# A transformer layer on eight cores: score operands gathered inside SBUF, two heads in one 128-row product, inputs laid out ahead

## The chip, the cores and the metric

The kernel runs on all 8 cores of one Trainium2 chip. Each core works alone on two of the 16 samples. The metric is the device time in microseconds (us) of the slowest core. Engines are named as in the profile: PE is TensorE, DVE is VectorE, ACT is ScalarE, POOL is GpSimd, and SP is the engine that only issues transfers.

## The reference

x has 16 samples of 512 tokens and 128 channels. The layer is attention and a mixture of experts, each with a residual and a layer norm behind it.

```python
q, k, v = split(x @ Wqkv + bqkv)          # 16 heads of 8 channels
q, k = rope(q), rope(k)
scores = q @ k.T * 8 ** -0.5              # causal, 512 x 512 for each head
out = softmax(scores) @ v
x = layernorm(x + out @ Wproj + bproj)
# router: softmax over 16 experts, 2 of 4 groups, then 4 experts
y = sum over experts of (silu(x @ w1[e]) * (x @ w3[e])) @ w2[e] * weight[e]
z = (silu(x @ ws1) * (x @ ws3)) @ ws2     # shared expert
x = layernorm(x + y + z)
```

## The kernel before, in words

A core has B = 2 samples, each with G = 4 groups of 4 heads: 8 attention groups, numbered j.

**Exact scores from bf16.** A head has only 8 channels. Each rotated query and key is split into three bf16 parts (`split_add`, `split_rest`, `split_last`, lines 472 to 491, with the rounding on ACT in `round_part`, line 715), and the products of the parts are summed in one matmul: the 9 combinations of 3 query parts and 3 key parts, 8 channels each, are 72 rows of contraction (`KROWS`). Three more rows hold the negative of the row maximum, so that the exponential needs no second pass. The operand tiles `qs` and `ks` have four slots, one for each group of a sample, so sample 1 writes over sample 0.

**How the rows are formed.** The parts stand in channel order. SP writes them to DRAM (`bounce_part`, line 568: 6 transfers of 128 KB for each sample) and reads them back repeated (`load_group`, line 575, for queries; `load_keys`, line 546, for keys; 288 KB each for a group). For sample 0 the keys are issued by ACT (line 745), for sample 1 by SP, group by group, after the group before in that slot has been scored.

**The opening.** SP loads x, an identity, the weights, the biases, the rotation tables, all in their given layouts (lines 556 to 566). PE transposes x. DVE reorders the weights into "plain" and "turned" copies (`spread`, line 1093). x and the weights are split in a high and a low half (`product`, line 856: three matmuls). Five products for each sample (q, turned q, k, turned k, v) follow. DVE adds the bias and multiplies by cosine or sine (`rope`, line 1118).

**The two passes over the scores.** `score_first` (line 951) computes the scores by query rows in 11 units for each group, into PSUM banks. `reduce_first` (line 1155) adds the mask on DVE and takes each row's maximum. POOL splits the maxima in three bf16 parts (`split_max`, line 658), PE turns them (item "m"), ACT copies them into `mrows` (`copy_mrows`, line 785) and sends them by a transfer into the last rows of `qs` (`load_mrows`, line 791). `score_second` (line 977) then computes the scores by key rows in 5 units for each group, ACT takes the exponential, POOL clears what is above the diagonal (`causal`, line 649), and PE multiplies by v (`weigh`, line 998).

**What sets the order.** Everything is in a fixed order, in tables: `FIRST_ENDS` says how many first units are done by each slot (5 slots for each group, first units two groups ahead), `ITEM_AT_SLOT` when PE does the small jobs that share one PSUM bank, `SIDE_AT_SLOT` when DVE does norms and the router. Engines are in order, so one that waits holds back all behind it. On POOL `split_max(0)` is followed by the addition of the projection's bias to x (`xb`, line 676) and then by the loop over slots, where `split_max(1)` comes first. On PE the job "m" of group 1 stands at the end of slot (0, 1), ahead of `score_second(0, 2)`.

**The weights of the experts** are loaded by SP after the parts of sample 1 (line 607, 8 transfers). After the attention comes a stretch with hidden layers (`hidden`, `down`), which the change touches only through the buffers in which some intermediate results lie.

Of the kernel before, what the change touches and what calls it, by code (L numbers as in the profile page):

```python
# [24 lines left out]
ALU = mybir.AluOpType  # L25
# [8 lines left out]
P = 128  # L34
# [8 lines left out]
KROWS = SPLIT * SPLIT * D  # L43
MROW = P - SPLIT
# [13 lines left out]
BF16_MINUS_ONES = float(np.uint32(0xBF80BF80).view(np.float32))  # L58
# [23 lines left out]
C_END = C_LESS + NGRP * NGRP  # L82


def constants():

    c = np.zeros((P, C_END), np.float32)
    c[:, C_ID:C_ID + P] = np.eye(P, dtype=np.float32)
    inv_freq = (np.float32(1.0) / np.float32(10000.0) ** (np.arange(0, D, 2, dtype=np.float32) / np.float32(D)))
    freqs = np.arange(T, dtype=np.float32)[None, :] * inv_freq.astype(np.float32)[:, None]  # L90
    channel_d = (np.arange(P) // HG) % D
    c[:, C_COS:C_COS + T] = np.cos(freqs)[channel_d // 2]
    c[:, C_SIN:C_SIN + T] = np.sin(freqs)[channel_d // 2]
    c[:, C_LESS - P:C_LESS] = np.triu(np.full((P, P), MASKED, np.float32), 1)
    c[:, C_LESS:C_END] = np.tril(np.ones((NGRP, NGRP), np.float32), -1).reshape(1, -1)
    return c
# [84 lines left out]
WARM = (6, 2, 1, 26)  # L181
# [4 lines left out]
WEIGHT_LOADS = 8  # L186
# [55 lines left out]
def layer_kernel(nc, x, wqkv, bqkv, wproj, bproj, gate_w, w1, w2, w3, ws1, ws2, ws3, consts, out):  # L242
    with ExitStack() as ctx:
# [3 lines left out]
        def sem(name):  # L247
# [6 lines left out]
        bcol = sb("bcol", [P, 4])  # L254
# [3 lines left out]
        gwrow = sb("gwrow", [NEXP, E])  # L258
        gwt = sb("gwt", [P, NEXP])
        less = sb("less", [P, C_END - C_LESS])  # L260
# [15 lines left out]
        qs = sb("qs", [P, G, HG * T], BF16)  # L276
        ks = sb("ks", [P, G, HG * T], BF16)

        sh = first_sh + [rows[:, g, half * 2 * T:half * 2 * T + 2 * T].bitcast(F32)
                         for rows in (qs, ks) for g in range(G) for half in range(HG // 2)]  # L280
# [3 lines left out]
        mparts = sb("mparts", [P, SPLIT, HG * TT], BF16)  # L284
        mrest = sb("mrest", [P, HG * TT])
# [30 lines left out]
        with ExitStack() as ctx_early:  # L316
            def early(name, shape, dt=F32):
                return ctx_early.enter_context(nc.sbuf_tensor(name, shape, dt))

            x_in = [early(f"x_in{b}", [P, TT, E]) for b in range(B)]  # L320
            brow = early("brow", [2, E])
            brope = early("brope", [2, 2, P])
            cos = early("cos", [P, T])
            sin = early("sin", [P, T])
            wraw = early("wraw", [P, 3 * E])
            wrope = early("wrope", [P, 4, P])
            wropeh = early("wropeh", [P, 4, P], F32R)
            wropel = early("wropel", [P, 4, P], F32R)
# [7 lines left out]
            parts = early("parts", [P, 2, SPLIT, T], BF16)  # L336
# [12 lines left out]
        bounce_q = nc.dram_tensor("bounce_q", [B, G, SPLIT, D, HG * T], BF16, kind="Internal").ap()  # L349
        bounce_c = nc.dram_tensor("bounce_c", [B, NEXP, T], F32, kind="Internal").ap()  # L350
        bounce_k = nc.dram_tensor("bounce_k", [B, G, D, SPLIT, HG * T], BF16, kind="Internal").ap()

# [5 lines left out]
        OPENING_BANK = {"q": psA[0][:, :], "qr": psA[1][:, :], "k": psB[0][:, 0:T], "kr": psB[0][:, T:2 * T],  # L360
                        "v": psB[1][:, 0:T]}
        OPENING_ORDER = list(OPENING_BANK)
        psBias = psB[1][:, T:2 * T]
        XT_BANK = [psM, psO]
# [5 lines left out]
        x_loaded = [sem(f"x_loaded{b}") for b in range(B)]  # L370
        ident_loaded = sem("ident_loaded")
        wqkv_loaded = sem("wqkv_loaded")
        brow_loaded = sem("brow_loaded")
        rows_loaded = sem("rows_loaded")
        tables_loaded = sem("tables_loaded")
        weights_loaded = sem("weights_loaded")
        brope_ready = sem("brope_ready")
        wrope_split = sem("wrope_split")
        biases_turned = sem("biases_turned")
        biases_ready = sem("biases_ready")  # L380
        gate_turned = sem("gate_turned")
        gate_ready = sem("gate_ready")
# [3 lines left out]
        ks_set = sem("ks_set")  # L386
        v_ones = sem("v_ones")
        psO_clear = sem("psO_clear")
        opening_own = sem("opening_own")
        xt_turned = sem("xt_turned")  # L390
        xth_ready = sem("xth_ready")
        xtl_ready = sem("xtl_ready")
        xt_ready = sem("xt_ready")
        opening_product = sem("opening_product")
        v_ready = sem("v_ready")
# [4 lines left out]
        bounced = [sem(f"bounced_{side}") for side in "qk"]  # L400
        qk_loaded = [sem(f"qk_loaded{g}") for g in range(G)]
# [61 lines left out]
        def rope_views(at, given):  # L463


            return (at[:, 0, :].rearrange("p (g d h) -> p g h d", g=G, d=D),
                    at[:, 1, :].rearrange("p (g d two h) -> p g h d two", g=G, d=D // 2, two=2),
                    given.rearrange("p (g h d) -> p g h d", g=G, h=HG),
                    given.rearrange("p (g h d two) -> p g h d two", g=G, h=HG, two=2))


# [9 lines left out]
        def split_rest(engine, ops, b, side):  # L481
            engine.wait_ge(part_ready[side][0], b + 1)
            if b:
                engine.wait_ge(part_ready[side][2], b)
            ops.tensor_tensor(rest[:, side, :], roped[:, side, :], parts[:, side, 0, :],  # L485
                              ALU.subtract).then_inc(rest_ready[side], 1)

        def split_last(engine, ops, b, side):
            engine.wait_ge(part_ready[side][1], b + 1)
            ops.tensor_tensor(parts[:, side, 2, :], rest[:, side, :], parts[:, side, 1, :],  # L490
                              ALU.subtract).then_inc(part_ready[side][2], 1)

# [51 lines left out]
        def load_keys(engine, b, g):  # L546

            rows = bounce_k[b, g].rearrange("d s n -> (d s) n")
            for a in range(SPLIT):
                engine.dma_start(ks[a * SPLIT * D:(a + 1) * SPLIT * D, g, :], rows).then_inc(qk_loaded[g], 16)  # L550

# [3 lines left out]
        def _(sp):  # L555
            sp.dma_start(x_in[0][:, :, :], xv[0]).then_inc(x_loaded[0], 16)
            sp.dma_start(identf[:, :], consts[:, C_ID:C_ID + P]).then_inc(ident_loaded, 16)
            sp.dma_start(wraw[:, :], wqkv).then_inc(wqkv_loaded, 16)
            sp.dma_start(brow[:, :], bqkv[0:2 * E].rearrange("(a n) -> a n", a=2)).then_inc(brow_loaded, 16)
            sp.dma_start(x_in[1][:, :, :], xv[1]).then_inc(x_loaded[1], 16)  # L560
            sp.dma_start(cos[:, :], consts[:, C_COS:C_COS + T]).then_inc(tables_loaded, 16)
            sp.dma_start(sin[:, :], consts[:, C_SIN:C_SIN + T]).then_inc(tables_loaded, 16)
            sp.dma_start(bv[:, :], bqkv[2 * E:3 * E].rearrange("(a n) -> a n", a=1).broadcast_to([P, E])).then_inc(rows_loaded, 16)
            sp.dma_start(mask[:, :], consts[:, C_MASK:C_LESS]).then_inc(rows_loaded, 16)
            sp.dma_start(bp[:, :], bproj.rearrange("(a n) -> a n", a=1).broadcast_to([P, E])).then_inc(rows_loaded, 16)
            sp.dma_start(gwrow[:, :], gate_w).then_inc(rows_loaded, 16)

            def bounce_part(b, side, n):

                sp.wait_ge(part_ready[side][n], b + 1)  # L570
                rows = (bounce_q[b, :, n, :, :].rearrange("g d (h t) -> g (d h) t", h=HG) if side == 0
                        else bounce_k[b, :, :, n, :].rearrange("g d (h t) -> (g d) h t", h=HG))
                sp.dma_start(rows, parts[:, side, n, :]).then_inc(bounced[side], 16)

            def load_group(b, g):

                sp.wait_ge(bounced[0], 16 * SPLIT * (b + 1))
                if b == 0:

                    sp.wait_ge(qs_clear, 1 + g // 2)  # L580
                else:

                    sp.wait_ge(b_scored, UNITS * (g + 1))
                rows = bounce_q[b, g].rearrange("s (d a) n -> (s d) a n", a=1).broadcast_to([SPLIT * D, SPLIT, HG * T])
                sp.dma_start(qs[0:KROWS, g, :], rows).then_inc(qk_loaded[g], 16)
                if b:
                    sp.wait_ge(bounced[1], 16 * SPLIT * (b + 1))
                    load_keys(sp, b, g)

            for n in range(SPLIT):  # L590
                bounce_part(0, 0, n)
                bounce_part(0, 1, n)
            for g in range(G):
                load_group(0, g)
            for side in range(2):
                for n in range(SPLIT):
                    bounce_part(1, side, n)
            for dst, src in (
                (wp[:, :], wproj),
                (less[:, :], consts[:, C_LESS:C_END]),  # L600
                (raw[0][:, 0:NEXP * INTER].rearrange("d (e i) -> d e i", e=NEXP), w1.rearrange("e d i -> d e i")),
                (raw[1][:, 0:NEXP * INTER].rearrange("d (e i) -> d e i", e=NEXP), w3.rearrange("e d i -> d e i")),
                (w2s[:, 0:NCH * E].rearrange("p (c d) -> p c d", c=NCH),
                 w2.rearrange("e i d -> (e i) d").rearrange("(c p) d -> p c d", p=P)),
                (raw[0][:, NCH * P:], ws1), (raw[1][:, NCH * P:], ws3), (w2s[:, NCH * P:], ws2),
            ):
                sp.dma_start(dst, src).then_inc(weights_loaded, 16)
            for g in range(G):
                load_group(1, g)
# [17 lines left out]
        def _(pool):  # L627
# [3 lines left out]
            nc.gpsimd.memset(ks[64:96, :, :].bitcast(F32), 0.0)  # L631
# [763 lines left out]
```

## Time and profile before

| | |
|---|---|
| median of 3 runs | 188.32 us (187.56 to 188.78) |
| profiled execution | 189.3 us, span of its slowest core (core 1) 187.6 us |
| spans of the 8 cores | 181.7 to 187.6 us |
| busy in the span: PE, DVE, POOL, ACT | 148.4, 130.6, 80.4, 77.6 us |
| transfers | 14.91 MB, 14963 packets |

Spans are measured from the first to the last instruction of a core; 1.7 us of the profiled execution lie outside. A busy share is a mean over the whole span, in which the opening, the eight attention groups and the expert stretch have different limits. Times in the rows are from the start of the span of core 1.

### The profile page before, as it was taken

The numbers are of one execution on the slowest core, as the hardware profiler recorded it, in microseconds if no ns is written. First come the engines' busy times: TensorE is split into PE (matmuls) and PEld (weight loads), VectorE is DVE, ScalarE is ACT, GpSimd is POOL, SyncE is SP. The second block draws the span as 40 slices with busy tenths as digits, with TensorE's granted clock in tenths as the row PEclk, the third lists the DMA queues.
The fourth block names the chain that finished last, engine by engine and source line by source line (L and its number), as shares of the span: only waits on it lengthen the run. The fifth ranks groups of instructions, "written<-read, shape, count | busy, mean of one in ns | idle before, by whom it ended". The sixth has DMA issues, their size and how long they took to land.

```text
span 187.6 us, 2734 instructions; the slowest of 8 cores (181.7 to 187.6 us)
## 1 busy us (share of the span) xinstructions
PE 148.4 (79%) x846; PEld 76.8 (41%) x846; DVE 130.6 (70%) x469; ACT 77.6 (41%) x110; POOL 80.4 (43%) x152
## 2 busy tenths in 40 slices
PE   6399930944798999898999999889978999971930
PEld 2178510311343343333334534548645667531300
DVE  4579830799479889989899962825984965375173
ACT  2135001110444996374855697664228333210111
POOL 8806602745053499534442456402508500235600
PEclk9969996575559999999999999999999999999685
DMA  4821447777903140405000000016920002891011
GB/s 92 202 72 37 127 93 172 184 202 185 231 11 102 28 114 21 125 5 122 8 3 0 4 3 3 0 32 159 221 46 0 0 2 34 189 209 29 0 56 56
DMA packets 14963, 14.91 MB, mean 80 GB/s; under 512 B 5682, under 2 KB 11332, under 8 KB 14948
## 3 DMA queue, kind: packets, MB, share of 16 engines
q1 hardware_dynamic: 14108, 13.46, 30.1%
q10 hardware_dynamic: 840, 1.28, 3.3%
q8 instruction: 7, 0.11, 0.2%
q14 instruction: 8, 0.07, 0.1%
HBM read 12.47 MB, written 2.16 MB: 78 GB/s over the span
## 4 chain that ended last, share of the span: by engine, by line
PE 36%; DVE 27%; issue 14%; DMA 11%; POOL 4%; ACT 4%; ACTq 1%; SPq 0%; POOLq 0%; DVEq 0%
DVE psA L1166 8%; PE psA L972 8%; PE psB L994 8%; PE psO L1013 7%; DMA ks<-bounce_k 4%; PE psO L1065 4%; POOL scratch L544 3%; DMA wraw<-in_L_attn_Wqkv 3%; DMA qs<-mrows 3%; PE psM L864 2%; DMA bounce_k<-parts 2%; DVE psB L1166 2%; PE psM L869 2%; DVE mx L1166 2%; DVE small L518 1%
## 5 line engine op out<-in xcount | busy, mean ns | idle before, releaser
L1166 DVE CUSTOM_DVE_ANT_0 psA<-psA,mask 128x384 f32<-128x384 f32 (+3 forms) x113 | 53.2, 520 | 16.5 <-PE psA L972 15.7
L820 ACT ACTIVATE probs<-psB 128x1024 f32<-128x1024 f32 x40 | 40.7, 1028 | 24.4 <-PE psB L994 24.3
L972 PE MATMUL psA<-ks,qs 125*128 125x384 bf16 (+3 forms) x113 | 30.8, 340 | 12.3 <-DMA ks<-bounce_k 7.9
L650 POOL TENSOR_SCALAR_AFFINE_SELECT probs<-probs 128x256 f32<-128x256 f32 (+2 forms) x72 | 25.9, 383 | 27.1 <-ACT probs L820 27.1
L994 PE MATMUL psB<-qs,ks 128*128 128x512 bf16 (+3 forms) x128 | 26.2, 321 | 1.9 <-DMA qs<-mrows 1.9
L1065 PE MATMUL psO<-scratch,w2s 128*128 128x512 f32 x34 | 18.7, 656 | 6.3 <-POOL scratch L544 4.0
L972 PEld LDWEIGHTS psA<-ks,qs 125*128 125x128 bf16 x113 | 9.8, 104 | 33.3 <-DVE mx L1166 18.0
L1013 PE MATMUL psO<-probs,v 128*9 128x512 f32 (+3 forms) x256 | 22.7, 435 | 0.0
L1166 DVE DVE_READ_ACCUMULATOR2_ANT mx<- 128x1 f32 x128 | 18.1, 142 | 0.0
L994 PEld LDWEIGHTS psB<-qs,ks 128*128 128x128 bf16 x128 | 11.7, 103 | 11.4 <-issue 3.2
L839 ACT ACTIVATE scratch<-psB 128x512 f32<-128x512 f32 x12 | 7.2, 600 | 15.6 <-PE psB L860 15.4
L544 POOL TENSOR_TENSOR scratch<-ks,probs 128x512 f32<-128x512 f32 x3 | 4.8, 1609 | 18.7 <-DMA probs<-bounce_c 18.7
L1065 PEld LDWEIGHTS psO<-scratch,w2s 128*128 128x128 f32 x34 | 6.8, 206 | 12.3 <-POOL scratch L544 4.8
L544 POOL TENSOR_TENSOR scratch<-qs,probs 128x512 f32<-128x512 f32 x6 | 8.0, 1351 | 4.8 <-DMA probs<-bounce_c 2.7
L721 ACT CAST parts<-roped 128x512 bf16<-128x512 f32 x4 | 2.5, 619 | 17.5 <-issue 12.0
L485 POOL TENSOR_TENSOR rest<-roped,parts 128x512 f32<-128x512 f32 x3 | 3.5, 1159 | 11.0 <-ACT parts L721 11.0
L544 DVE TENSOR_TENSOR scratch<-ks,probs 128x512 f32<-128x512 f32 x5 | 4.3, 898 | 5.0 <-DMA probs<-bounce_c 5.0
L858 PE MATMUL psB<-xh,w1h 128*128 128x512 f32 x12 | 7.5, 624 | 0.0
L1013 PEld LDWEIGHTS psO<-probs,v 128*9 128x9 f32 x256 | 4.1, 88 | 7.3 <-issue 7.1
L1166 DVE CUSTOM_DVE_ANT_0 psB<-psB,mask 128x512 f32<-128x512 f32 (+3 forms) x15 | 6.9, 529 | 0.0
L662 POOL CAST mparts<-mx 128x16 bf16<-128x16 f32 x8 | 1.6, 196 | 11.4 <-DVE mx L1166 11.4
L839 ACT ACTIVATE scratch<-psA 128x512 f32<-128x512 f32 x6 | 3.6, 598 | 6.3 <-PE psA L860 6.2
(182 smaller groups left out, 269.5 us busy)
## 6 DMA issues: line engine op xcount, KB each, us to landing
probs<-bounce_c SPq DMA_DIRECT2D x4, 640.0 KB, 10.1
qs<-bounce_q SPq DMA_DIRECT2D x8, 288.0 KB
ks<-bounce_k ACTq DMA_DIRECT2D x12, 96.0 KB
ks<-bounce_k SPq DMA_DIRECT2D x12, 96.0 KB
scratch<-in_L_ffn_w SPq DMA_DIRECT2D x2, 512.0 KB, 7.4
probs<-bounce_c SPq DMA_DIRECT2D x4, 256.0 KB, 6.0
bounce_q<-parts SPq DMA_DIRECT2D x6, 128.0 KB
bounce_k<-parts SPq DMA_DIRECT2D x6, 128.0 KB, 4.0
```

The costliest lines, as they stand in the source:

```text
L544: ops.tensor_tensor(a[m % A_BUFS], sh[m], chosen[b][:, ch, :], ALU.mult).then_inc(a_ready[m in WEIGHT_ON_VECTOR], 1)
L650: return nc.gpsimd.affine_select(out=ap, in_=ap, compare_op=ALU.is_ge, fill=0.0, base=0, pattern=[[0, heads], [1, P]], channel_multiplier=-1)
L820: nc.scalar.activation(probs[:, j % 2, u, :], psB[(UNITS * j + u) % 2][:, :], ACT.Exp, scale=SCALE).then_inc(exp_done, 1)
L839: nc.scalar.activation(s[n % S_BUFS], hidden_bank(n, 0), ACT.Silu).then_inc(silu_ready, 1)
L858: nc.tensor.matmul(dst, weights_h, right_h, start=start, stop=False)
L864: last = nc.tensor.transpose(bank[:, P * t:P * t + P], source[t], identf[:, :])
L869: last = nc.tensor.matmul(dst[:, width * t:width * t + width], left[:, P * t:P * t + P], right, start=True, stop=True)
L972: last = nc.tensor.matmul(bank[:, width * i:width * i + width], qs[0:MROW, g, T * h + P * qt:T * h + P * qt + P], ks[0:MROW, g, T * h:T * ...
L994: last = nc.tensor.matmul(psB[n % 2][:, col:col + T - P * kt], ks[:, g, at + P * kt:at + P * kt + P], qs[:, g, at + P * kt:at + T], start= ...
L1013: last = nc.tensor.matmul(psO[32 * h:32 * h + VCOLS, P * kt:T], v[j // G][:, kt, HG * (j % G) + h, :], probs[:, j % 2, unit, at:at + T - P ...
L1065: nc.tensor.matmul(psO[:, :], w2s[:, at], hidden_values(m), start=first, stop=last).then_inc(y_added, 1)
L1166: last = nc.vector.tensor_tensor_reduce(out=scores_at, in0=scores_at, in1=mask[:, T - width:T], scale=1.0, scalar=MASKED, op0=ALU.add, op1 ...
```

## The change

**Host side.** The inputs come in the layouts that the core needs: x also transposed (`xt_in`), the columns of Wqkv already in plain and turned order with the biases as four extra columns (`wqk_in`), the gate weights transposed, the expert weights as one row per partition. The sign of the turned channels is in the sine table. PE's transposes of x, DVE's `spread`, the turned biases and the turned gate weights go away; so do the `WARM` matmuls between them (6, 2, 1 and 26 become 8 and 12).

**Rows of the operands.** `qs` and `kz` exist once for each sample. A channel's partition is 64 i + 8 d + 2 g + a, for channel d of head 4 g + 2 a + i. A row set is formed by transfers from `parts` straight into the operand tile, without DRAM. Six combinations of parts are kept (`COMBOS`) instead of nine. For each sample there are 6 transfers of 128 KB for queries, 12 of 64 KB for keys, and 2 small ones with minus ones.

**Two heads in 128 partitions.** A product contracts all 128 partitions, where the queries of head i = 0 lie in the lower and of head i = 1 in the upper 64. `kz` holds for each i a copy of the keys with the other half at zero. The number and the shapes of the score matmuls stay as they are, except that `score_first` contracts 128 rows instead of 125.

**Clears.** DVE clears `qs[0]`. POOL clears `kz[0]` at the start (4096 f32 values in each of 128 partitions), and, after its split work of sample 0, `qs[1]` (2048 values) and `kz[1]` (4096), and only then fills `v[0]` and `v[1]` with ones.

**Order.** On SP: the maxima's rows move from ACT's queue to SP's, as two transfers for each group, with group 0's behind all the row transfers of sample 1. The loads of x in its plain layout (`xb`) and of the projection's bias move from the start to behind these. The loads of w1 and w3 move ahead of the row transfers of sample 1. `score_first` of a sample waits for all its rows at once.

```diff
+COMBOS = ((0, 0), (0, 1), (0, 2), (1, 0), (1, 1), (2, 0))
+MSLOT = len(COMBOS)
-WARM = (6, 2, 1, 26)
+WARM = (8, 12)
-        qs = sb("qs", [P, G, HG * T], BF16)
-        ks = sb("ks", [P, G, HG * T], BF16)
+        qs = [sb(f"qs{b}", [P, G, 2, T], BF16) for b in range(B)]
+        kz = [sb(f"kz{b}", [P, 2, G, 2, T], BF16) for b in range(B)]
...
+        QK_LOADS = 16 * (MSLOT + 2 * MSLOT + 2)
+        def load_queries(engine, b, part):
+            engine.wait_ge(part_ready[0][part], b + 1)
+            engine.wait_ge(qs_clear, b + 1)
+            for combo, (of_q, _) in enumerate(COMBOS):
+                if of_q == part:
+                    engine.dma_start(qs[b][combo:P:8, :, :, :], parts[:, b, 0, part, :]).then_inc(qk_loaded[b], 16)
+        def load_keys(engine, b, part):
+            engine.wait_ge(part_ready[1][part], b + 1)
+            engine.wait_ge(kz_clear, b + 1)
+            for combo, (_, of_k) in enumerate(COMBOS):
+                if of_k == part:
+                    for i in range(2):
+                        engine.dma_start(kz[b][64 * i + combo:64 * i + 64:8, i, :, :, :],
+                                         parts[64 * i:64 * i + 64, b, 1, part, :]).then_inc(qk_loaded[b], 16)
...
         def _(sp):
+            sp.dma_start(xt[0][:, :], xt_in[0]).then_inc(xt_loaded[0], 16)
+            sp.dma_start(cos[:, :], consts[:, C_COS:C_COS + T]).then_inc(cos_loaded, 16)
+            sp.dma_start(sin[:, :], consts[:, C_SIN:C_SIN + T]).then_inc(sin_loaded, 16)
+            sp.dma_start(xt[1][:, :], xt_in[1]).then_inc(xt_loaded[1], 16)
+            load_minus_ones(sp, 0)
+            sp.dma_start(mask[:, :], consts[:, C_MASK:C_LESS]).then_inc(mask_loaded, 16)
+            load_queries(sp, 0, 0)
+            load_keys(sp, 0, 0)
+            load_queries(sp, 0, 1)
+            load_queries(sp, 0, 2)
+            sp.dma_start(bv[:, :], ...).then_inc(rows_loaded, 16)
+            for n, source in enumerate((w1_in, w3_in)):
+                sp.dma_start(raw[n], source).then_inc(raw_loaded, 16)
+            load_minus_ones(sp, 1)
+            for part in range(SPLIT):
+                load_queries(sp, 1, part)
+                load_keys(sp, 1, part)
+            def load_mrows(j):
+                sp.wait_ge(item_free, item_no("m", j))
+                half = SPLIT * 2 * TT
+                for i in range(2):
+                    sp.dma_start(qs[j // G][64 * i + MSLOT:64 * i + 8 * SPLIT:8, j % G, :, :],
+                                 mrows[half * i:half * i + half, :]).then_inc(mrows_loaded, 16)
+            load_mrows(0)
+            for b in range(B):
+                sp.dma_start(xb[b][:, :, :], xv[b]).then_inc(x_loaded, 16)
+            sp.dma_start(bp[:, :], bproj...).then_inc(rows_loaded, 16)
+            sp.dma_start(wp...); gwt; less; w2s
+            for j in range(1, NG):
+                load_mrows(j)
...
         def _(pool):
+            clear(kz[0]...).then_inc(kz_clear, 1)
+            split_rest_last(0, 0)
             pool.wait_ge(ident_loaded, 16)
             nc.gpsimd.tensor_copy(identb[:, :], identf[:, :]).then_inc(identb_ready, 1)
+            clear(qs[1]...).then_inc(qs_clear, 1)
+            clear(kz[1]...).then_inc(kz_clear, 1)
+            for b in range(B):
+                nc.gpsimd.memset(v[b][:, :, :, :], 1.0).then_inc(v_ones, 1)
             for side in range(2):
+                split_add(pool, nc.gpsimd, 1, side)
+                split_rest_last(1, side)
...
             split_max(0)
+            pool.wait_ge(x_loaded, 16 * B)
+            pool.wait_ge(rows_loaded, 16 * 2)
             for b in range(B):
+                nc.gpsimd.tensor_tensor(xb[b][:, :, :], xb[b][:, :, :], bp..., ALU.add).then_inc(xb_ready, 1)
...
         def _(act):
+            act.dma_start(wqk[:, 0:2 * P], ...); wqk[:, 2 * P:]; wv; identf
+            high_x_in(0); high_wqk(0); high_wqk(1); high_x_in(1)
             for n in range(2):
                 for side in range(2):
                     round_part(0, side, n)
+            load_keys(act, 0, 1)
+            load_keys(act, 0, 2)
...
         def _(dve):
+            low_x_in(0); low_wqk(0); low_wqk(1); low_x_in(1)
+            rope(0, q), rope(0, qr), split_add(0, 0), rope(0, k), rope(0, kr), split_add(0, 1)
+            rope(1, q), split_rest(0, 1), rope(1, qr), split_last(0, 1), rope(1, k), rope(1, kr)
+            for b in range(B):
+                values(b)
...
             def score_first(j, unit):
-                if unit == 0:
-                    pe.wait_ge(qk_loaded[g], 16 * (1 + SPLIT) * (b + 1))
+                if unit == 0 and g == 0:
+                    pe.wait_ge(qk_loaded[b], QK_LOADS)
...
-                                            qs[0:MROW, g, T * h + P * qt:T * h + P * qt + P], ks[0:MROW, g, T * h:T * h + width],
+                                            qs[b][:, g, h // 2, P * qt:P * qt + P], kz[b][:, h % 2, g, h // 2, 0:width],
```

## Rows read from the trace of the kernel before

**Rows 1.** The page's 40 slices of the span, 4.69 us each, in tenths.

```profile
PE   6399930944798999898999999889978999971930
PEclk9969996575559999999999999999999999999685
DMA  4821447777903140405000000016920002891011
```

**Rows 2.** The chain that ended last, in order: start us, us, what.

```profile
19.82 4.51 DMA bounce_k<-parts
...
25.68 7.39 DMA ks<-bounce_k
...
42.98 4.75 DMA qs<-mrows
...
47.78 1.03 PE psB L994 x3
```

**Rows 3.** Stretches: us, busy of five engines, PEclk, DMA share, GB/s last.

```profile
2.00:6.00 4.00, 3.52 (x11) 1.45 (x9) 1.50 (x2) 0.46 (x2) 3.96 (x2) 1.00 0.77 184
6.00:12.00 6.00, 2.98 (x11) 2.20 (x11) 4.75 (x13) 1.34 (x4) 2.88 (x2) 0.78 0.63 160
20.00:23.00 3.00, 3.00 (x15) 1.37 (x14) 2.52 (x5) 0.00 (x0) 1.72 (x2) 1.00 0.55 149
26.00:33.00 7.00, 0.00 (x0) 0.00 (x0) 0.00 (x0) 1.10 (x2) 1.15 (x1) 0.77 0.75 170
```

**Rows 4.** Timeline of DVE to 34 us: start us, us, instruction, [idle before].

```profile
11.29 0.69 DVE L1107 TENSOR_TENSOR xtl<-psO,xth 128x512 fp32r<-128x512 f32 x1 [0.62 <-ACT xth L725]
12.54 0.75 DVE L1126 SCALAR_TENSOR_TENSOR rope_cos<-psA,bcol,cos 128x512 f32<-128x512 f32 x1 [0.56 <-PE psA L860]
15.49 0.69 DVE L478 TENSOR_TENSOR roped<-rope_cos,rope_sin 128x512 f32<-128x512 f32 x1
16.87 1.02 DVE L485 TENSOR_TENSOR rest<-roped,parts 128x512 f32<-128x512 f32 x1
18.57 1.21 DVE L490 TENSOR_TENSOR parts<-rest,parts 128x512 bf16<-128x512 f32 x1
33.76 0.70 DVE L1166 CUSTOM_DVE_ANT_0 psA<-psA,mask 128x512 f32<-128x512 f32 x1 [8.57 <-PE psA L972]
```

**Rows 5.** Timeline of POOL, same columns.

```profile
0.79 3.50 POOL L631 MEMSET ks<- 32x4096 f32 x1 [0.29 <-POOLq L1384]
19.17 0.76 POOL L644 CAST identb<-identf 128x128 bf16<-128x128 f32 x1
19.88 0.58 POOL L645 MEMSET v<- 128x576 f32 x1
34.32 1.27 POOL L478 TENSOR_TENSOR roped<-rope_cos,rope_sin 128x512 f32<-128x512 f32 x1
36.32 1.15 POOL L485 TENSOR_TENSOR rest<-roped,parts 128x512 f32<-128x512 f32 x1 [0.73 <-ACT parts L721]
38.20 1.15 POOL L490 TENSOR_TENSOR parts<-rest,parts 128x512 bf16<-128x512 f32 x1 [0.73 <-ACT parts L721]
41.18 0.20 POOL L662 CAST mparts<-mx 128x16 bf16<-128x16 f32 x1 [1.83 <-DVE mx L1166]
42.19 2.48 POOL L676 TENSOR_TENSOR xb<-x_in,bp 128x512 f32<-128x512 f32 x2
```

**Rows 6.** Transfers being issued (their time on the issuing queue) and the PE turn of group 1's maxima.

```profile
19.82 0.54 SPq L573 DMA_DIRECT2D bounce_k<-parts  x1
57.75 1.50 SPq L550 DMA_DIRECT2D ks<-bounce_k  x3
52.41 0.29 PE L888 MATMUL psM<-identb,mparts 128*48 128x128 bf16 x1
109.28 0.73 ACTq L797 DMA_DIRECT2D qs<-mrows  x1
111.76 0.60 PE L994 MATMUL psB<-qs,ks 128*128 128x512 bf16 x3
```

More of the change, by code:

```diff
@@ L335, in layer_kernel @@
             rest = early("rest", [P, 2, T])
-            parts = early("parts", [P, 2, SPLIT, T], BF16)
+            parts = early("parts", [P, B, 2, SPLIT, T], BF16)
         r = sb("r", [P, TT, E])
@@ L568, in bounce_part @@
[L568 to L607, printed above, removed]
@@ L883, in item @@
                     pe.wait_ge(item_free, no - 1)
+                else:
+                    pe.wait_ge(v_ready, 1)
                 if name == "m":
@@ L1133, in values @@
+                dve.wait_ge(rows_loaded, 16)
                 dve.wait_ge(v_ones, b + 1)
[L1134 to L1140 removed]
+                for half in range(2):
+                    last = nc.vector.tensor_tensor(
+                        v[b][:, 2 * half:2 * half + 2, :, 0:D],
+                        OPENING_BANK[b]["v"][:, 2 * P * half:2 * P * half + 2 * P].rearrange("p (t h d) -> p t h d", t=2, d=D),
+                        bv[:, :].rearrange("p (a h d) -> p a h d", a=1, d=D).broadcast_to([P, 2, H, D]), ALU.add)
@@ L1141, in _ @@
+                last.then_inc(v_ready, 1)
+            for name in ("q", "qr"):
+                rope(0, name)
+            split_add(dve, nc.vector, 0, 0)
+            for name in ("k", "kr"):
                 rope(0, name)
             split_add(dve, nc.vector, 0, 1)
-            values(0)
+            rope(1, "q")
             split_rest(dve, nc.vector, 0, 1)
-            rope(1, "q")
+            rope(1, "qr")
             split_last(dve, nc.vector, 0, 1)
-            for name in ("qr", "k", "kr"):
+            for name in ("k", "kr"):
@@ L1376, with laid_out, rows @@
         "L0_ffn_w1", "L0_ffn_w2", "L0_ffn_w3", "L0_ffn_ws1", "L0_ffn_ws2", "L0_ffn_ws3"]
+def laid_out(given):
+    wqkv, bqkv = given["L0_attn_Wqkv"], given["L0_attn_bqkv"]
+    straight = channels()
+    pairs = straight ^ 1
+    takes = [straight, pairs, E + straight, E + pairs]
+    def rows(name, shared):
+        return np.concatenate([given[name].transpose(1, 0, 2).reshape(E, NEXP * INTER), given[shared]], axis=1)
+    w2 = np.concatenate([given["L0_ffn_w2"].reshape(NEXP * INTER, E), given["L0_ffn_ws2"]], axis=0)
+    return dict(
+        in_wqk=np.concatenate([wqkv[:, take] for take in takes] + [bqkv[take][:, None] for take in takes], axis=1),
+        in_wv=wqkv[:, 2 * E:],
+        in_bqkv=bqkv,
+        in_wproj=given["L0_attn_Wproj"],
+        in_bproj=given["L0_attn_bproj"],
+        in_gate_w=given["L0_ffn_gate_w"].T,
+        in_w1=rows("L0_ffn_w1", "L0_ffn_ws1"),
+        in_w3=rows("L0_ffn_w3", "L0_ffn_ws3"),
+        in_w2=w2.reshape(NC1, P, E).transpose(1, 0, 2).reshape(P, NC1 * E),
+        in_constants=constants(),
+    )
 def kernel(**inputs):
```

329 lines of the change are left out of this document (133 added, 196 removed).

## The prediction

> **What bounds the kernel now.** I read the page's slices first, then the chain of waits in order of time, then the timelines of DVE, POOL and the issuing queues at the places where the chain is a transfer.
>
> In the slices [rows 1] PE is busy nine tenths or so from the 11th slice to the end of the attention, but it is nearly empty in the 6th and 7th (23 to 33 us), while the DMA row there stands at 7. Its clock falls to 0.5 to 0.7 in the slices behind. The chain says what that hole is [rows 2]: the last bounce write takes 4.5 us, the read back of keys 7.4 us, and later the maxima's rows of group 0 take 4.75 us to land, at 47.73. The second scores start at 47.78. From there on the chain runs through PE, DVE and ACT, with no transfer of the row operands in it. So the change can win only ahead of 47.78 in the old time, and I ask when each of two events comes: the first `reduce_first` (33.76, [rows 4]) and the first `score_second` (47.78, [rows 2]).
>
> **The opening products.** The new order on DVE is split x0, split both weight halves, split x1, and only then the first rope. So x1 transposed, the fourth 256 KB load of SP beside 389 KB on ACT's queue, sets the start: 1.41 MB. Before, loads moved at 184 GB/s from 2 to 6 us and at 160 GB/s from 6 to 12 [rows 3], which gives 0.74 MB by 6.0 and the rest by 10.2. As the new rows are longer (2 KB against 512 B for x) I allow down to 8.5 and take 9.2. ACT's cast (0.6) and DVE's 0.69 [rows 4] make 10.5, against 12.54 for the first rope now [rows 4]. PE's transposes and `spread` are gone, but most of what they took is spent waiting for that load. The first products are done by about 8.5 and hide under it.
>
> DVE then has rope at 0.75, add at 0.69, rest at 1.02, last at 1.21 [rows 4] in the order of the diff: q part 0 of sample 0 is rounded by 13.3, k part 0 by 15.5, q part 2 by 17.4 (POOL), k part 2 by 18.6. Before, the last part was there at 19.8 [rows 4]. So 1.2 us.
>
> **Rows of sample 0.** The issues take 0.54 us for 128 KB and 0.5 us for a smaller one [rows 6]; SP has 9 of them after 13.3 and a wait for k part 0, and is through at 19.7, ACT at 19.9. The data are 6 x 128 KB + 12 x 64 KB = 1.57 MB, against 2.3 MB read after 0.79 MB written before. The trace has no transfer from SBUF to SBUF. Its nearest rows are the bounce writes, of the same 1 KB pieces out of SBUF: 149 GB/s at a DMA share of 0.55; and the read back, 170 GB/s at a share of 0.75 [rows 3]. The upper bound is 149/0.55 = 270 GB/s, a lower one the 149 itself. That is 5.8 to 10.5 us; as issues spread over 6 us and leave gaps I take 9.5, nearest to the read back. From 13.9: 23.4, and 1.5 us to land (a small transfer takes 111.76 - 109.28 = 2.5 us from issue to use, 0.73 of it the issue [rows 6]): 25.0.
>
> **POOL sets the first reduction.** Behind its split of sample 0 (to 17.4) stand the identity cast 0.76, the clear of `qs[1]` (half of 3.5, so 1.75), the clear of `kz[1]` 3.5 and two fills at 0.58 [rows 5]: 24.8. DVE's `values` wait for the fills, 1.4 us for both, then it clears a bank, 0.5: 26.5. So the first reduction comes at 26.5 instead of 33.76, by this wait and not by the rows, and its 11 units of group 0, 33.76 to 41.0, end at 33.7.
>
> **The maxima of group 0.** POOL's split of sample 1 is twice (1.27 + 1.15 + 1.15) plus four gaps for ACT of 0.73 [rows 5], less where they overlap: 9.8, from 24.8 to 34.6. Then `split_max(0)` takes 42.2 - 41.2 = 1.0 [rows 5]: 35.6, and ACT has `mrows` at 36.2. Before, that was 42.95. But SP is still issuing: k part 0 of sample 1 is ready at 31.5, six issues to 34.3, then 2 + 4 + 1 + 2 more with k part 2 waiting for 34.6, to 38.4. Two maxima transfers at up to 0.73 each [rows 6] end at 39.8. The queue has data too: sample 0 to 23.4, 1.18 MB of w1 and w3 at 190 GB/s (between the 184 and what I allow for long rows) to 29.6, q part 0 to 31.5, and the other 1.18 MB of sample 1 in 7.2 us to 38.7 or a little later. So the rows land at 41.8, not 47.73: **-6.0 us**. Before, 4.75 us of it were a wait behind the weights; here the place behind sample 1 costs as much.
>
> At this point a rule of the Trainium skill bears ("DMA: Bandwidth & Descriptors", in "Why a DMA increments its semaphore by 16 and not by 1"): a transfer uses the largest number of engines up to 16 that divides the slowest dimension of both sides. The read back has 72 and 24 rows, hence 12 engines, and the share of 0.75 agrees. By that rule each key transfer, with 8 rows at the destination, has 8 engines. At the 170/12 = 14 GB/s of an engine, keys move at 113 GB/s and a sample's rows take 7.0 + 3.5 = 10.4 us, and the maxima land about 1 us later than by my sum.
>
> **What takes some of it back.** x in its plain layout and the projection's bias, 576 KB, are now issued behind the maxima, 39.8 to 41.1. POOL waits for them directly behind `split_max(0)`, ahead of `split_max(1)`. Before they had long been there. They land 3.2 us after their issue starts at 180 GB/s, plus 1.5: 44.5. Then 2.48 for the additions [rows 5] and 1.0 for the maxima: 48.0, and PE's turn of them is held until then. Now it comes 52.41 - 47.78 = 4.6 us after the first second scores [rows 6, 2], which would be 46.4. PE is in order, and the second scores and the next first units stand behind it, so PE and DVE both stop: 1.6 us by these figures. Of the parts the landing is the least sure, as data of sample 1 may still be in the queue: **+2.1**, with bounds 0 (loads 2 us faster) and 4.
>
> **The loop.** The score matmuls keep count and shape. ACT loses 8 issues of 0.73, but they lie under the exponential that runs beside them; SP issues two transfers instead, a little earlier. 0, bounds -0.5 and +0.5. The clears of `kz[0]` and `qs[0]` lie where such clears lay. WARM matmuls fill idle PE. The expert stretch is unchanged, and its loads have more time than before.
>
> **Sum.** 189.3 - 6.0 + 2.1 = 185.4 for the profiled execution. The median shown is 1.0 below that execution, so I forecast 184.4 in its terms.
>
> **Rivals.**
> - *The row transfers are slow, and it ends slower.* Place: the queue between 13.9 and the maxima of group 0, which must pass 3.14 MB of rows and 1.24 MB of weights and bias. It decides from the point where the maxima land after 47.8 - 2.1 = 45.7, that is 29.8 us for all, 6.5 of them for the weights: below 3.14/23.3 = 135 GB/s. The 149 row is near, but with the engines only half busy; the 170 row speaks against. At 110 GB/s the maxima land at 50.9: 189.5 + 4.0, about 192 to 193. Chance 0.17. By the Trainium skill's rule above it would be a little likelier.
> - *POOL's wait for x costs nothing, and the queue is fast* (270 GB/s when full, x and bias landed by 42): the maxima at 40.8 by the issues, no stall: 181. With `low_x_in(1)` early as well: 180. Chance 0.18.
> - *The gain is lost in the slow clock.* The clock was at half in the 11th and 12th slices, around the first second scores [rows 1]. If the idle PE between 38 and 48 keeps it low 5 us longer, three second scores take 1.03 us instead of 0.60 [rows 2, 6], and PE's work of such 5 us lasts 2 to 2.5 us more: 187. For it: both waits are now close together. Chance 0.13.
> - *The rows do not matter*, since the loop is paced by something with a time of its own. Nothing in the chain of waits behind 47.78 supports it. Chance 0.04: 188.
> - Forecast: 184.4, 182 to 186.5, chance 0.48.
>
> **Numbers.** The range of 8 in 10 goes from 179.8 (the fast rival) to 189.5 (part of the slow one). A measurement can tell about 1% from no change, which is 1.9 us. Faster by more than that takes the forecast nearly whole (0.46) and the fast rival (0.18): 0.64. Within 1%: the clock and the indifferent rival, some of the slow one: 0.20. Slower: 0.16.
>
> **What would show it.** First reduction at 26 to 27, its wait ended by `v` (POOL's fills); the maxima of group 0 landed at 41 to 42; POOL idle before line `xb` and PE idle ahead of the turn of group 1's maxima by 1.5 to 3 us; from there to the end the same 135 us as now. Wrong would be: first scores after 30 (slow rows), or a first reduction released by the rows rather than POOL, or a loop of other length than before.

## The result and the profile after

The change made the kernel slower: 193.44 us (median of 4 runs, 193.14 to 194.22) against 187.94 us, a ratio of 1.029 (95% interval 1.024 to 1.035). The ratios here and below leave out slow runs (a die at a lower clock, or a run over 1.5% above the fastest of its kernel), while the medians count every run. The profiled execution took 194.2 us, its slowest core 192.5 us from first to last instruction, against 189.3 and 187.6 before. So the span grew by 4.9 us. The forecast was a gain of 3.9 (188.3 to 184.4).

The page after, its slices of 4.81 us each, in tenths:

```profile
PE   7687055548019999898999999969979899973930
PEclk9999755855555999999999999999999999997596
DMA  6704674435810000000000000006930002890011
```

The empty stretch of [rows 1] in the 6th and 7th slices is shorter (now it is the 5th, with three half full ones behind it), but there is a new one in the 11th and 12th (48 to 58 us), with the DMA row at 8 and then 1, and the clock at 0.5 from the 9th to the 13th. The chain of waits of after names it (start us, us, what):

```profile
31.24 0.64 SPq L498
...
40.40 0.59 SPq L498
41.05 0.78 SPq L586
...
44.88 8.18 DMA bp<-in_bproj
53.19 2.48 POOL xb L668 x2
57.08 0.97 PE psB L954 x3
```

The chain no longer waits on a DRAM bounce. From 31.24 it is SP alone, which issues 15 row transfers of sample 1 one behind the other and at 41.05 the maxima's rows (the lines left out are nearly all such issues). Then it waits on the load of the projection's bias. The timeline of after shows the whole of it (start us, us, instruction, [idle before <- what ended it]):

```profile
25.55 1.03 PE L932 MATMUL psA<-kz,qs 128*128 128x512 bf16 x2 [7.74 <-DMA kz<-parts]
28.07 0.76 DVE L1087 TENSOR_TENSOR v<-psM,bv 128x256 f32<-128x256 f32 x2 [8.78 <-DMA bv<-in_bqkv]
41.05 1.55 SPq L586 DMA_DIRECT2D qs<-mrows  x2
43.74 1.04 PE L954 MATMUL psB<-qs,kz 128*128 128x512 bf16 x3 [1.58 <-DMA qs<-mrows]
53.19 2.48 POOL L668 TENSOR_TENSOR xb<-xb,bp 128x512 f32<-128x512 f32 x2 [14.71 <-DMA bp<-in_bproj]
56.80 0.27 PE L866 MATMUL psM<-identb,mparts 128*48 128x128 bf16 x1 [8.38 <-POOL mparts L659]
58.51 0.70 DVE L1122 CUSTOM_DVE_ANT_0 psA<-psA,mask 128x512 f32<-128x512 f32 x1 [9.29 <-PE psA L932]
```

The reader is to see a line of engines, each stopped by the one ahead: POOL stands 14.7 us until the bias has landed, adds it, splits the maxima of group 1, then PE turns them after 8.4 us of waiting, and DVE has its next unit after 9.3 us.

Three differences between the slowest cores give the whole of the 4.9 us. The first second scores (43.74 against 47.78 in [rows 2]) come 4.0 us earlier. From there to PE's turn of group 1's maxima it is 13.1 us against 52.41 - 47.78 = 4.6 [rows 2, 6]: +8.4. From that turn to the end it is 192.5 - 56.8 = 135.7 against 187.6 - 52.4 = 135.2: +0.5. -4.0 + 8.4 + 0.5 = 4.9.

### The profile page after: what moved, and what is told of

It reads as the page before. It is cut to its first block, busy times and chain, and to the rows that moved or that the text cites. A ratio compares the mean times of both kernels' runs of the same rounds, so it can differ in the third digit from the quotient of the medians.

```text
span 192.5 us, 2667 instructions; the slowest of 8 cores (184.9 to 192.5 us)
## 1 busy us (share of the span) xinstructions
PE 144.9 (75%) x820; PEld 73.2 (38%) x820; DVE 126.4 (66%) x462; ACT 77.2 (40%) x108; POOL 80.2 (42%) x152
## 4 chain that ended last, share of the span: by engine, by line
PE 33%; DVE 19%; issue 16%; POOL 11%; DMA 8%; SPq 7%; ACT 4%; ACTq 0%; POOLq 0%; DVEq 0%
PE psA L932 7%; PE psB L954 7%; PE psO L974 7%; DVE psA L1122 5%; PE psO L1026 4%; DMA bp<-in_bproj 4%; SPq L498 4%; DMA xt<-in_xt 4%; POOL scratch L557 3%; PE psM L839 2%; PE psM L844 2%; POOL kz L621 2%; POOL roped L465 1%; POOL xb L668 1%; POOL rest L472 1%
## 5 line engine op out<-in xcount | busy, mean ns | idle before, releaser
L1122 DVE CUSTOM_DVE_ANT_0 psA<-psA,mask 128x384 f32<-128x384 f32 (+3 forms) x113 | 53.1, 519 | 16.2 <-PE psA L932 15.0
L932 PE MATMUL psA<-kz,qs 128*128 128x384 bf16 (+3 forms) x113 | 31.7, 347 | 14.8 <-DMA kz<-parts 7.7
L641 POOL TENSOR_SCALAR_AFFINE_SELECT probs<-probs 128x256 f32<-128x256 f32 (+2 forms) x72 | 25.9, 383 | 27.2 <-ACT probs L799 27.2
L954 PE MATMUL psB<-qs,kz 128*128 128x512 bf16 (+3 forms) x128 | 26.3, 322 | 1.6 <-DMA qs<-mrows 1.6
L932 PEld LDWEIGHTS psA<-kz,qs 128*128 128x128 bf16 x113 | 9.8, 104 | 36.7 <-DVE mx L1122 24.0
L557 POOL TENSOR_TENSOR scratch<-kz,probs 128x512 f32<-128x512 f32 x6 | 9.1, 1517 | 18.9 <-DMA probs<-bounce_c 17.9
L954 PEld LDWEIGHTS psB<-qs,kz 128*128 128x128 bf16 x128 | 11.8, 104 | 11.3 <-issue 3.4
L866 PE MATMUL psM<-identb,mparts 128*48 128x128 bf16 x8 | 1.9, 239 | 10.2 <-POOL mparts L659 10.2
L777 ACT COPY mrows<-psM 48x128 bf16<-48x128 bf16 x8 | 2.1, 259 | 17.0 <-PE psM L866 16.9
L668 POOL TENSOR_TENSOR xb<-xb,bp 128x512 f32<-128x512 f32 x2 | 2.5, 1260 | 14.7 <-DMA bp<-in_bproj 14.7
L472 POOL TENSOR_TENSOR rest<-roped,parts 128x512 f32<-128x512 f32 x3 | 3.5, 1156 | 10.5 <-ACT parts L724 10.5
L893 PE MATMUL psB<-probs 128*128 128x512 bf16 x20 | 6.3, 480 | 1.2 <-DVE probs L1048 1.2
L621 POOL MEMSET kz<- 128x4096 f32 x2 | 7.0, 3508 | 0.3 <-POOLq L1365 0.3
```

Of the source, the lines that this page charges most:

```text
L557: ops.tensor_tensor(a[m % A_BUFS], sh[m], chosen[b][:, ch, :], ALU.mult).then_inc(a_ready[m in WEIGHT_ON_VECTOR], 1)
L621: return nc.gpsimd.memset(tile, 0.0)
L641: return nc.gpsimd.affine_select(out=ap, in_=ap, compare_op=ALU.is_ge, fill=0.0, base=0, pattern=[[0, heads], [1, P]], channel_multiplier=-1)
L932: last = nc.tensor.matmul(bank[:, width * i:width * i + width], qs[b][:, g, h // 2, P * qt:P * qt + P], kz[b][:, h % 2, g, h // 2, 0:width ...
L954: last = nc.tensor.matmul(psB[n % 2][:, col:col + T - P * kt], kz[b][:, h % 2, g, h // 2, P * kt:P * kt + P], qs[b][:, g, h // 2, P * kt:T ...
L1122: last = nc.vector.tensor_tensor_reduce(out=scores_at, in0=scores_at, in1=mask[:, T - width:T], scale=1.0, scalar=MASKED, op0=ALU.add, op1 ...
```

## The experiments

Each is an edit of the kernel after; the ratios are against the kernel before on the same chip.

**1. POOL's order alone.** The transfers stay where they are.

```diff
-            pool.wait_ge(x_loaded, 16 * B); pool.wait_ge(rows_loaded, 16 * 2)
-            for b in range(B): ... xb[b] = xb[b] + bp       # behind split_max(0)
+                    if (j, u) in ((3, 0), (4, 0)):          # in POOL's loop, same waits
+                        ... xb[j - 3] = xb[j - 3] + bp
```

> Only POOL's order changes: the addition of the projection's bias to x moves from directly behind split_max(0) to slots (3, 0) and (4, 0). All transfers stay. Theory A (POOL's wait for x and the bias, 14.7 us in the trace of after, holds the maxima of group 1 and with them PE): PE's turn of group 1's maxima comes 4.6 us after the first second scores, as before the change, instead of 13 us; total 193.4 - 8.4 = 185.0 (184 to 186), faster than before the change by 1 to 2%. Theory B (the slow transfers themselves, or the low clock, hold the loop): the wait moves to the rows of group 1's maxima, which stand behind x, the bias and w2 on SP's queue, and the total stays above 190.

Measured: 186.78 us, ratio 0.990 (0.984 to 0.996). One move on one engine turns the loss into a gain of 1%, so the mechanism of theory A holds: POOL's place in line was the stop, and PE's turn came 4.6 us after the first second scores (48.65 against 44.02). The total is 1.8 us over the 185.0 of A and outside its 184 to 186. The wait that theory B named is there, though its total (over 190) is refuted:

```profile
44.02 1.03 PE L954 MATMUL psB<-qs,kz 128*128 128x512 bf16 x3 [1.40 <-DMA qs<-mrows]
54.63 0.90 PE L954 MATMUL psB<-qs,kz 128*128 128x512 bf16 x3 [1.60 <-DMA qs<-mrows]
```

The second line is the start of group 1: with the stop gone, the rows of its maxima, queued behind x, the bias and w2, are the next to be late, by 1.6 us on this core, the slowest (0 to 0.6 on the others).

**2. The bias as 128 rows.** In the kernel one row of 512 bytes in DRAM is read into 128 partitions.

```diff
-            sp.dma_start(bp[:, :], bproj.rearrange("(a n) -> a n", a=1).broadcast_to([P, E]))
+            sp.dma_start(bp[:, :], bproj)
-        in_bproj=given["L0_attn_bproj"],
+        in_bproj=np.tile(given["L0_attn_bproj"][None, :], (P, 1)),
```

> Only the source of the projection's bias changes: 128 rows in DRAM, one per partition, instead of one 512-byte row read 128 times. Place and order stay. Theory C (reading one row 128 times is what makes this transfer land 8.2 us after its issue): it lands 3 to 5 us earlier, POOL's wait ends near 49, total 189 to 190. Theory D (all transfers of all cores in this stretch share something, and the bias only stands last among those waited for): landing within 1 us of after's, total 193 to 194.

Measured: 188.92 us, ratio 1.002 (0.998 to 1.005): 4.5 us less than after, with the same number of bytes in the same place of the same queue. Theory C holds for the total. The list of transfers gives name, queue, count, KB and the time from issue to landing. After:

```profile
xb<-in_x SPq DMA_DIRECT2D x2, 256.0 KB, 4.2
bp<-in_bproj SPq DMA_DIRECT2D x1, 64.0 KB, 8.2
wp<-in_wproj SPq DMA_DIRECT2D x1, 64.0 KB, 7.1
```

and with 128 rows:

```profile
xb<-in_x SPq DMA_DIRECT2D x2, 256.0 KB, 3.9
bp<-in_bproj SPq DMA_DIRECT2D x1, 64.0 KB, 3.7
wp<-in_wproj SPq DMA_DIRECT2D x1, 64.0 KB, 2.6
```

These are the slowest cores of each. It is not only the bias: what stands behind it in the queue was as late (wp 7.1 against 2.6). A stretch of the trace shows the engines held (us, busy of five engines, PEclk, DMA share, GB/s). After:

```profile
48.00:52.00 4.00, 0.42 (x1) 0.00 (x0) 1.22 (x4) 0.00 (x0) 0.00 (x0) 0.50 0.88 32
```

and with 128 rows:

```profile
48.00:52.00 4.00, 1.18 (x2) 0.17 (x2) 1.97 (x6) 0.35 (x1) 2.87 (x5) 0.50 0.49 157
```

After, the DMA engines are 88% busy with 32 GB/s. By core the bias took 3.7 to 8.8 us to land in the profiled execution of after, and 3.3 to 3.7 with 128 rows. So the single row is not slow on every core. Where it took 3.7 to 4.3 us, the spans are the shortest, 184.9 to 185.9; where it took 7.0 to 8.8, they are 189.3 to 192.5. The eighth core breaks the order (4.7 us, span 189.6), so the bias is not all that sets the cores apart.

**3. The bias early, x late.** The bias moves to SP's empty time at 6 us, with a semaphore of its own; its line at the old place goes.

```diff
             sp.dma_start(mask[:, :], consts[:, C_MASK:C_LESS]).then_inc(mask_loaded, 16)
+            sp.dma_start(bp[:, :], ...).then_inc(bp_loaded, 16)
```

> Only the bias transfer moves, to SP's empty time at 6 us (behind the mask), with a semaphore of its own; x in its plain layout stays behind the maxima's rows. By theory C or D alike POOL then waits for x alone, issued 42.6 to 44.8 with 4.2 us to landing: wait ends at 48 to 49 instead of 53.2, total 193.4 - 4.5 = 189 (188 to 190). If x lands as late as the bias did, the total stays at 193.

Measured: 188.57 us, ratio 1.0005 (0.997 to 1.004), as expected, and POOL's wait now ends with x:

```profile
48.85 2.48 POOL L669 TENSOR_TENSOR xb<-xb,bp 128x512 f32<-128x512 f32 x2 [9.16 <-DMA xb<-in_x]
```

**4. Both early.**

```diff
             sp.dma_start(mask[:, :], consts[:, C_MASK:C_LESS]).then_inc(mask_loaded, 16)
+            for b in range(B):
+                sp.dma_start(xb[b][:, :, :], xv[b]).then_inc(x_loaded, 16)
+            sp.dma_start(bp[:, :], ...).then_inc(bp_loaded, 16)
```

> x in its plain layout and the bias both move to SP's empty time at 6 us, behind the mask. POOL's order stays. Theory A: no wait on POOL behind split_max(0), total 185 (184 to 186), the same as with POOL's addition moved. If the 576 KB disturb the opening (they move from 7 to 10 us, row transfers start at 13.2), the first reduction would come later than 30.1.

Measured: 185.21 us, ratio 0.984 (0.981 to 0.987), as expected, and 1.6 us better than experiment 1, where the queue kept its load; the slowest run here and the fastest there are level at 185.4. The opening did not suffer: the value bias was used at 27.2 to 29.5 by core, against 27.5 to 29.5 in after.

**5. The value bias early too** (on top of 4): its transfer goes from behind sample 0's row transfers to ahead of the mask.

> The kernel with x and the projection's bias loaded early (185.2), and the value bias too, ahead of the mask instead of behind the row transfers of sample 0. Theory E (SP's own issuing sets the first second scores: 18 row transfers of sample 1 stand ahead of the maxima's rows of group 0, through at 41.7): the first reduction comes at 26 to 27 instead of 29.6, the maxima of group 0 are ready by 35.5 instead of 38.4, and the total stays at 185.2 within 0.7. Theory F (the first reduction sets it): total 182.5.

Measured: 185.28 us, ratio 0.984 (0.978 to 0.989). No change, as theory E had it, although DVE starts its reductions earlier (26.6 to 27.6 by core instead of 29.3 to 31.6): on the slowest cores PE now waits 5.94 us for the maxima's rows instead of 2.76 (44.61 in this run, 44.34 in the one before).

**6. Group 0's maxima ahead of 9 of sample 1's transfers** (on top of 4).

```diff
             for part in range(SPLIT):
+                if part == 1:
+                    load_mrows(0)
                 load_queries(sp, 1, part)
                 load_keys(sp, 1, part)
-            load_mrows(0)
```

> The kernel with x and the projection's bias loaded early (185.2), and the maxima's rows of group 0 issued on SP ahead of parts 1 and 2 of sample 1 (9 transfers). Theory E: they are issued when ready, at 38.4 instead of 41.7, the first second scores come 3 us earlier: 182.2 (181.5 to 183). Theory F: the same 182.2, as the first reduction decides from there. If the data of the key transfers, not their issue, hold the queue: over 184.

Measured: 188.49 us, ratio 0.998 (0.994 to 1.003). A miss for both theories, by 6 us. The trace of core 2, which is not the slowest:

```profile
40.22 0.27 PE L868 MATMUL psM<-identb,mparts 128*48 128x128 bf16 x1 [1.70 <-POOL mparts L661]
...
50.31 1.55 SPq L586 DMA_DIRECT2D qs<-mrows  x2
...
54.00 0.61 PE L956 MATMUL psB<-qs,kz 128*128 128x512 bf16 x3 [1.40 <-DMA qs<-mrows]
```

The maxima of group 0 were turned only at 40.2 on this core, because the value bias still held the first reduction: by core it was used at 27.7 to 30.3, much as in experiment 4. So their rows could go out only 1 to 2 us earlier (38.8 to 41.4 by core, against 40.8 to 42.7 in 4). SP takes its work in order: it stood from 36.0 to 40.8 for these maxima, with nine transfers of sample 1 behind them. So group 1's rows, turned at 48.2, were issued at 50.3, behind the rest of sample 1 and w2. On the slowest core (of a run of 189.6 us, the longest of the ten) PE waited 2.1 us for them, and the granted clock there was 0.50 (1.2 GHz) from 56 to 60 us, where on the slowest core of experiment 4 it was 1.00 (2.4 GHz).

**7. 5 and 6 together.**

> Both moves together on the kernel with x and the projection's bias loaded early. Theory E: maxima ready at 35.5, their rows issued behind k part 0 of sample 1 at 35.8, first second scores at 38.5 instead of 44: 179.5 (178.5 to 181), so the two moves bring together more than the sum of what each brings alone (0 and 3). A version that beats the kernel before by about 4.5%.

Measured: 184.57 us, ratio 0.978 (0.971 to 0.985). That is 5 us over the 179.5 expected. The first second scores come at 39.07, near the 38.5 forecast. But the end does not follow:

```profile
39.07 1.03 PE L956 MATMUL psB<-qs,kz 128*128 128x512 bf16 x3 [0.47 <-DMA qs<-mrows]
...
50.98 1.03 PE L956 MATMUL psB<-qs,kz 128*128 128x512 bf16 x3 [2.90 <-DMA qs<-mrows]
```

**8. Group 1's maxima ahead of w2** (on top of 7).

```diff
+            load_mrows(1)
             sp.dma_start(wp[:, :], wproj).then_inc(weights_loaded, 16)
...
-            for j in range(1, NG):
+            for j in range(2, NG):
                 load_mrows(j)
```

> The kernel with both moves (184.6), and the maxima's rows of group 1 issued on SP ahead of wp, gwt, less and the 576 KB of w2. Theory G (in the kernel with both moves PE waited 2.9 us at 50.98 for these rows, which were issued at 45.97 behind w2 in the same queue): the wait goes, the rows are issued when ready at 44.2 and land at 46.5, total 184.6 - 2.9 = 181.7 or a little less (180 to 182). Theory H (with the first second scores 5 us earlier, DVE's first units are the next to be late): the wait at 51 becomes one for first units, total over 183.5.

Measured: 179.54 us, ratio 0.956 (0.948 to 0.963): 5.0 us less than experiment 7, where 2.9 was expected. From PE's turn of group 1's maxima to the end it is 178.2 - 44.1 = 134.1 us, 1.1 less than before; in experiment 7 it was 182.6 - 43.7 = 138.9. The page of this kernel has no hole behind the opening's (5th and 6th slices), and the clock is full from the 11th slice on, where after had it from the 14th:

```profile
PE   7669109467899989899999998799897999836920
PEclk9999855858999999999999999999999999995696
```

The clock is likely to have a part in the 2 us that the wait alone doesn't explain. The same stretch (us, busy of five engines, PEclk, DMA share, GB/s) in experiment 7, behind the wait:

```profile
52.00:56.00 4.00, 4.00 (x19) 1.03 (x16) 2.27 (x11) 1.02 (x1) 1.43 (x6) 0.50 0.00 0
```

and in this kernel:

```profile
52.00:56.00 4.00, 4.00 (x40) 1.65 (x33) 3.24 (x11) 3.82 (x6) 1.66 (x7) 1.00 0.14 54
```

The granted clock of experiment 7 was full from 44 to 48 us, PE was idle most of 48 to 52 (1.10 us busy), and then the clock was at half for 4 us with PE busy throughout. At half the clock such 4 us hold about 2 us of work (three second scores take 1.03 instead of 0.60 us [rows 2, 6]). That is an estimate; no run varied the clock alone.

**9. POOL's clears in its empty time** (on top of 8): `qs[1]`, `kz[1]` and v are filled ahead of the split of sample 0.

> As the kernel with group 1's rows ahead of w2, and POOL clears qs[1] and kz[1] and fills v in its empty time from 4.3 to 13.3 us, ahead of its split of sample 0, instead of behind it. POOL's split of sample 1 starts at 18 instead of 24.3. The first reduction is then set by the rows of sample 0 (25.5) instead of by v, and group 0's maxima are ready by 34.6 instead of 35.4: 0.8 us off, and up to 1.5 with SP's issues of sample 1 earlier: 1 us under the other kernel. If the key transfers of sample 1 then collide with those of sample 0 and the weights, 0 or a loss.

Measured: 179.18 us, ratio 0.953 (0.948 to 0.958). 0.4 us under 8, which the intervals do not separate. Expected was 1 us; the first reduction came at 26.4 to 27.1 by core, hardly earlier than in 8, and not at 25.5. It is the fastest version run, 8.8 us under before.

**10. The kernel of experiment 8 with the value bias back in its place.**

> As the kernel with both moves and group 1's rows ahead of w2, but the value bias back behind the row transfers of sample 0. The first reduction waits for it (27.5 to 30.3 in the runs so far, by core), so the maxima of group 0 are ready at 38.4 to 40.8 and there is a wait on the slowest core of up to 5 us against the kernel without it: 2.5 to 4.5 us over it, 184 to 186. If the value bias is hidden here too, the same time as that kernel.

Measured: 184.24 us, ratio 0.979 (0.974 to 0.985): the late value bias costs 4.7 us against experiment 8, as nothing else hides it now. In experiment 5 the same move had cost nothing. So it is a loss of the same kind as that of the projection's bias, and was merely covered by it.

**11. The same, with the value bias as 128 rows.**

> As the kernel with the value bias back behind sample 0's rows (184.2), but read from 128 rows in DRAM, one per partition, instead of one row read 128 times. Theory C (a row read 128 times is slow by itself): it lands 2.5 us or more earlier than 6.8 us after its issue, the first reduction comes by 27, total 180.5 to 182. Theory D (it is late only by its place behind the row transfers): total 184 within 0.7.

Measured: 180.64 us, ratio 0.959 (0.954 to 0.964), 3.6 us less than 10. On the slowest cores the transfer lands 4.4 us after its issue instead of 6.8, and DVE uses it at 26.89 instead of 29.22; by core it is 3.9 to 4.8 against 4.6 to 7.4. The first reduction came at 28.95, not by 27 as expected, since `values` and the clear of a bank still stand between. The total is in the range of theory C, which holds for a second tensor.

## Why the prediction was wrong, step by step

- **What bounds before, and where a gain can lie**: right. The stretch from PE's turn of group 1's maxima to the end kept its length within 0.5 us.
- **Opening products**: right. Expected first rope 10.5, measured 10.44.
- **Rows of sample 0**: right. Expected 25.0, measured 25.55 for the first product, with gaps in the issue as assumed. Behind 32 us, where almost only key rows move, the rate was 92 GB/s at a share of 0.33 (of the stretch 32 to 35), 17 GB/s for each busy engine, like the bounce writes of [rows 3]. At one 64 KB transfer issued each 0.64 us, the queue could give 102 GB/s at most, so this rate shows no limit of the transfers themselves. By the rule of the Trainium skill ("DMA: Bandwidth & Descriptors", "Why a DMA increments its semaphore by 16 and not by 1") these transfers run on 8 engines; a share under a half is in keeping with it and does not prove it.
- **POOL sets the first reduction, at 26.5**: missed. POOL had filled v at 24.3, but DVE waited for the value bias until 28.07 and the first reduction came at 30.1. I had not looked at who else `values` waits for. With that bias early the first `values` came at 24.24, on POOL's fill, and the first reduction at 26.51 (experiment 7, slowest core): the sum was right for the wait that it named. Measured alone, the miss was free; it cost 4.7 us once the waits behind it were gone (experiment 10).
- **Maxima of group 0, -6.0 us**: mis-sized, -4.0. SP needs 0.59 us for a key transfer and 0.60 for a query transfer where I took 0.50 and 0.54, and some 0.05 between two of them. So the 15 issues from k part 0 of sample 1 on took 9.8 us, 31.2 to 41.0. The prediction let them end at 38.4, 6.9 us behind 31.5; even by its own prices they are 7.6. From the start of the maxima's issue to their use it took 2.7 us instead of 3.4, which gave 0.7 back. The 2.5 us from issue to use in the prediction [rows 6] was no landing time: the row at 111.76 shows no wait for a transfer. That SP's issues decide here, and not the first reduction, is what experiment 5 shows.
- **What takes some of it back, +2.1 us, bounds 0 and 4**: this is the step that failed and turned the sign. The mechanism was the one described, in every link: POOL's wait, the addition of 2.48, PE held at the turn of group 1's maxima. Its size was +8.4, beyond the upper bound of 4. (The prediction's own figures gave 1.6; the 2.1 had half a microsecond more without a term for it.) I let the bias land at 44.5, from 576 KB at 180 GB/s; it landed at about 53.1. Of these 8.6 us half is the later issue: it began at 44.88 where I had about 40.6, as SP was through 2.6 us later and the two loads of x took 2.2 us to issue. The other half is the transfer, 8.2 us from issue to landing where I had 3.9: I priced 64 KB as bytes, and as one row read 128 times it took 4 to 5 us more on the slowest core (experiment 2: 8.2 against 3.7 to landing, 4.5 us of total time). Most of that price was to be had from the list of transfers of before, which I did not use:

```profile
bv<-in_L_attn_bqkv SPq DMA_DIRECT2D x1, 64.0 KB, 5.9
bp<-in_L_attn_bproj SPq DMA_DIRECT2D x1, 64.0 KB, 6.6
```

- **The slower rival** (row transfers under 135 GB/s) ended near the measured time by another road and is refuted: the rows of sample 0 came at 25.55 and the maxima's at 43.7, not behind 45.7. (Its sum of 189.5 + 4.0 has no working: its own landing at 50.9 is 3.2 behind that of before.) The rival without POOL's wait gave 181. Experiment 4 has no such wait and came to 185.2, as SP's issues were through at 41 and not sooner; 179.5 took three more moves in the queue (experiments 5, 6 and 8).
- **The slow clock** as a rival doesn't explain the loss: the clock was at half until about 57 us before and about 63 us after, yet from the turn of group 1's maxima to the end only 0.5 us were added. It is likely to have taken a share in experiments 6 and 7, behind a wait in the loop.
- **The loop, 0**: right for after. It holds only while rows of the maxima are not behind a large load: PE waited 1.6 us in experiment 1, 2.1 in 6 and 2.9 in 7 at the start of group 1 for them (slowest cores).

What is not settled: how much of the 2 us that experiment 8 brought beyond the wait is the clock, and why the landing of the value bias varies by 2 to 3 us between the cores of one execution (used at 27.5 to 29.5 in after, at 26.6 to 29.7 in experiment 10).

## What to carry to other kernels

A load that moves from the start of a kernel to a later place takes on a deadline: ask, for the engine that first waits for it, what stands behind that wait in its order, and price the load by its own landing time in the trace, not by its bytes. On one issuing queue, small rows that the next stage needs go ahead of large loads that are needed late; but a transfer that has to wait for its data holds what stands behind it, as in experiment 6. Look at the trace again behind each such move: in experiments 1, 6 and 7 mending one late transfer made another the next to be late. A gain of a redesign and the loss of its ordering can hide each other; here the redesign was 2.9% slower than before in its first order and 4.4% faster (experiment 8) once five loads or sets of rows had moved in the queue. How much of this is the new data path, the host's layouts or the order itself was not measured apart.

## What the runs showed of the hardware

- A transfer that reads one 512-byte row of DRAM into 128 partitions, issued by each of the 8 cores, landed 2.4 to 4.5 us later on the slowest cores than one that reads 128 rows of the same total size (8.2 against 3.7, 6.8 against 4.4), and what was queued behind it was late too (7.1 against 2.6). In that time the DMA engines show as 88% busy at 32 GB/s. On some cores of the same execution the single row landed in 3.7 us, like the 128 rows. Whether it takes the eight cores together was not tried.
- A transfer of 64 KB and one of 128 KB within SBUF take the issuing queue nearly the same, 0.59 and 0.60 us. With 15 of them in a row the queue's issuing, 9.8 us, and not the data decided when the next rows could go.
- Behind 4 us in which PE was busy for 1.10 us, the granted clock was 0.50 for the next 4 us with PE busy throughout (experiment 7). PE did 19 matmuls in them, where the kernel of experiment 8 did 40, of other shapes in part, at 1.00.
